# The value products of an attention round in five groups in place of nine

## What was changed

The table that places the value products is rewritten. Their number, their operands and their order among each other stay the same; only the score tiles after which they are issued differ. The part of a group that stood two tiles ahead of the rest now stands together with it.

```diff
-VALUES_AFTER = {7: [(0, 0)], 9: [(0, 1)], 11: [(1, 0), (7, 1)], 13: [(1, 1)], 15: [(2, 0), (6, 1)], 17: [(2, 1)],
-                19: [(5, 1), (3, 0)], 21: [(3, 1)], 23: [(4, 1)]}
+VALUES_AFTER = {9: [(0, 0), (0, 1)], 13: [(1, 0), (7, 1), (1, 1)], 17: [(2, 0), (6, 1), (2, 1)],
+                21: [(5, 1), (3, 0), (3, 1)], 23: [(4, 1)]}
```

## What the kernel has to compute

```python
scores = jnp.einsum('bhqd,bhkd->bhqk', q, k) / math.sqrt(D_HEAD)
causal = jnp.tril(jnp.ones((n, n), dtype=bool))
scores = jnp.where(causal[None, None], scores, -jnp.inf)
attn = jax.nn.softmax(scores, axis=-1)
out = jnp.einsum('bhqk,bhkd->bhqd', attn, v)
...
x = x + 0.5 * _L0_ffn_ref(_layernorm(x, axis=-1), ...)
x = x + _L0_attn_ref(_layernorm(x, axis=-1), ...)
x = x + 0.5 * _L0_ffn_ref(_layernorm(x, axis=-1), ...)
```

## Where the time went without the edit

| | |
|---|---|
| time, median of 3 runs | 687.15 us (686.66 to 687.42) |
| span of the profiled execution | 686.7 us |
| TensorE (PE) busy | 597.1 us, 87% |
| VectorE (DVE) busy | 490.1 us, 71% |
| ScalarE (ACT) busy | 413.9 us, 60% |
| GpSimd (POOL) busy | 311.1 us, 45% |

### One profiled run, no edit

How to read it: one execution, slowest core, us unless ns; L and a number is a source line. 1 busy time by engine, 2 the same in 40 slices (tenths; PEclk the granted TensorE clock), 3 DMA queues, 4 the chain that set the end, 5 groups by cost and what they waited for, 6 DMA issues and landing times. The chain is left out here.

```text
span 686.7 us, 13513 instructions
## 1 busy us (share of the span) xinstructions
PE 597.1 (87%) x3890; PEld 390.9 (57%) x3890; DVE 490.1 (71%) x998; ACT 413.9 (60%) x602; POOL 311.1 (45%) x466
## 2 busy tenths in 40 slices
PE   3688879778865999999999999999999787888887
PEld 2476668657744545444444454444445466766676
DVE  7889998888867066555566665555666699988884
ACT  3274443444142988888888888888888532333331
POOL 5345675477362343434344434343444444444452
PEclk9789999999996999999999999999999999999999
DMA  8522353444369123333232234332322234343333
GB/s 226 154 63 64 124 184 93 154 145 130 112 198 324 31 68 96 99 100 94 66 99 70 71 95 99 99 95 66 99 76 48 63 93 114 95 110 100 79 78 93
DMA packets 44979, 73.26 MB, mean 107 GB/s; under 512 B 8464, under 2 KB 19088, under 8 KB 44944
## 3 DMA queue, kind: packets, MB, share of 16 engines
q1 hardware_dynamic: 43216, 69.70, 36.8%
q10 hardware_dynamic: 1728, 3.15, 1.5%
HBM read 47.40 MB, written 25.43 MB: 106 GB/s over the span
## 5 line engine op out<-in xcount | busy, mean ns | idle before, releaser
L875 ACT ACTIVATE pr<-ps 128x1024 f32<-128x1024 f32 x288 | 275.6, 1027 | 40.9 <-PE ps L1500 32.7
L1482 PE MATMUL ps<-qz,kst 128*128 128x512 f32 (+2 forms) x768 | 181.9, 370 | 2.4 <-issue 2.4
L1482 PEld LDWEIGHTS ps<-qz,kst 128*128 128x128 f32 x768 | 120.9, 191 | 104.2 <-ACT pr L875 86.7
L699 POOL TENSOR_SCALAR_AFFINE_SELECT pr<-pr 128x256 f32<-128x256 f32 x224 | 103.3, 461 | 142.4 <-ACT pr L875 142.4
L1500 PE MATMUL ps<-pr,vv 128*32 128x512 f32 (+3 forms) x1536 | 153.2, 495 | 0.0
L773 ACT ACTIVATE tu<-ps 128x512 f32<-128x512 f32 x80 | 47.5, 593 | 99.5 <-PE ps L1312 97.8
L1229 DVE RECIPROCAL half<-half 128x1024 f32<-128x1024 f32 x15 | 98.3, 6552 | 0.5
L593 POOL TENSOR_TENSOR pr<-pr 128x512 f32<-128x512 f32 x64 | 81.8, 1287 | 37.0 <-DMA pr<-g_d 16.8
L1359 PE MATMUL ps<-w,pr 128*128 128x128 f32 x640 | 85.8, 283 | 9.3 <-POOL pr L593 9.2
L1359 PEld LDWEIGHTS ps<-w,pr 128*128 128x128 f32 x640 | 82.8, 199 | 16.0 <-POOL pr L593 8.5
L1222 DVE COPY half<-ps 128x512 f32<-128x512 f32 x16 | 11.0, 690 | 79.2 <-PE ps L1500 79.2
(11 more groups left out here) (135 smaller groups left out, 768.6 us busy)
## 6 DMA issues: line engine op xcount, KB each, us to landing
pr<-g_d SPq DMA_DIRECT2D x32, 512.0 KB, 6.5
v_d<-vst SPq DMA_DIRECT2D x32, 256.0 KB, 2.4
vv<-v_d SPq DMA_DIRECT2D x16, 512.0 KB, 3.4
qst<-qh_d SPq DMA_DIRECT2D x32, 128.0 KB, 2.6
kst<-kh_d SPq DMA_DIRECT2D x32, 128.0 KB, 3.1
m_d<-mrow SPq DMA_DIRECT2D x4, 512.0 KB, 6.4
qh_d<-rh SPq DMA_DIRECT2D x8, 256.0 KB, 2.0
ql_d<-rl SPq DMA_DIRECT2D x8, 256.0 KB, 2.3
```

Of the source, the lines that this page charges most:

```text
L699: pool.affine_select(out=blocks, in_=blocks, compare_op=ALU.is_ge, fill=0.0, base=0, pattern=[[0, 2], [1, P]], channel_multiplier=-1).then ...
L875: act.activation(pr[:, k % PROBS, :], psS[k % RING], ACT.Exp, scale=SCALE).then_inc(exp_done, 1)
L1482: ins = pe.matmul(psS[k % RING][:, c:c + n], kst[:, p, kb * P:(kb + 1) * P], qz[:, p, g, q:q + n], start=True, stop=True)
```

## Timing with the edit

The kernel now needs 3.1% more time.

The kernel after the change took 708.98 us (median of four runs, 708.32 to 710.4), the kernel before 686.9 us beside it. The ratio is 1.0306, with a 95% interval of 1.0273 to 1.034: slower by about 22 us.

What follows compares the result with a forecast made beforehand. A closed chain through ScalarE's exponentials and TensorE's products was to bound the stretches of four: 0.41 us more in each of three, about 1.26 us a round, 20 us in 16 rounds, so 707 us; range 697 to 712 us.

Steps and rivals of the forecast that it cites:

- chain: In each stretch of four: two exponentials, hop, last score tile, both value slots, release; 4.79 against 4.38 us.
- hop from ScalarE to TensorE: Between the second exponential's end and the last score tile: about 0.13 us.
- last score tile: The score tile ahead of the value slots, waiting for the second exponential: 0.62 us, half of the pair's 1.24.
- two value slots with the release: End of the chain: first slot about 0.9 us, second from its start to the released exponential 1.19 us.
- the wait for the residual add: Last round, before score tile 15: loses the value products that covered it, costing under 1 us.
- stretch of six exponentials: The fourth stretch of a round: 6.64 us by the chain against 6.61 before, nearly unchanged.
- The way to the other side: Last score's wait hidden, TensorE sets the pace: four alternations of about 0.3 us saved a round, 668 us; faster 0.08.

## Looking back

### Why the prediction was right

The change made the kernel 22 us slower, 708.98 us after 686.9; 707 us had been forecast, within 697 to 712. Some words first. A value slot is the value products that the kernel before issues at one place; a block is two value slots in a row; an alternation is TensorE's way from score products to value products and back. A stretch is the time from one wait of ScalarE for freed probability slots to the next: a round has three stretches of four exponentials and one of six.

**The main cause.** Score tiles have three places in PSUM, so the score of tile k waits for the exponential of tile k-3, and the value products of a group release the probability slots that the next exponentials need. With both value slots of a group behind four score tiles, these waits close into a chain: two exponentials (1.94 us), a hop from ScalarE to TensorE (0.05), the last score tile (0.67), both value slots (1.86), the release (0.19). That is 4.71 us, the measured length of the stretch, where TensorE's work without a gap took 4.36 us before. Moving the four blocks one score tile later, so that the chain holds a third exponential, lengthened that stretch to 5.61 us and the kernel to 765.36 us (one run); moving them and the single slot behind them one tile earlier gave 692.86 us. Number and size of the blocks were the same in all three, so it is where a block stands that set the time.

**The sum held, with errors that partly cancelled.** The forecast had 4.79 us for each stretch of four; 4.71 to 4.78 were measured. Its hop from ScalarE to TensorE was 0.13 us and measured 0.05; its last score tile was 0.62 and took 0.66 to 0.73; its two value slots with the release were 2.09 and took 2.05. A round was to grow by 1.26 us and grew by 1.28. Luck has a part in that: the forecast set all three stretches against 4.38 us, where one took 4.25 before, and this made up for chains that came out shorter.

Fifteen rounds, from the first released exponential of the first round to that of the last, took 294.00 us before (229.49 to 523.49) and 313.20 after (231.45 to 544.65), 19.2 more. The last round, from there to the last copy of its products, took 13.51 against 12.39 us, 1.1 more; the wait for the residual add in it, forecast at under 1 us, shows as 0.78 us of TensorE's idle time. The first exponentials of the first round took 0.45 more. The first exponential itself starts 1.5 us later (222.16 against 220.65), where nothing was changed; in the traces of the four other variants it starts at 221.8 to 223.1 us. No run looked into this part.

**Only the stretches of four pay.** The forecast left the stretch of six exponentials nearly unchanged, 6.64 us by the chain against 6.61 of TensorE's own work; it took 6.67. With only the block that closes the six put together the kernel took 689.29 us against 687.97, no difference clear of the noise; with only a block that closes four put together it took 693.53.

**The way to the other side had about the right price, and its condition failed.** The forecast named four alternations saved in a round, about 0.3 us each and 668 us for the kernel, as what could make it faster if the last score tile's wait were hidden. It showed no row for the 0.3 us, but the traces come near it. Two value slots apart take 1.00 us each from their start to the next score product, together 1.86, which saves 0.14 us. The score tiles beside an alternation get shorter too: before, two tiles between value slots start at 407.84 and 408.47 us and the next slot at 409.08, so they take 0.63 and 0.61; with the groups one tile earlier, tiles of the same shapes start at 414.37, 415.00 and 415.52, and the one with score tiles on both sides takes 0.52. That is about 0.1 at either end, and some 0.34 us for an alternation, an estimate, as no run has a whole stretch without a wait. None of it reached the time, for the last score tile's wait was not hidden: by that estimate TensorE's own work in the stretch of 4.71 us is about 4.0 us, and the chain set its length. The Trainium skill, TensorEngine Tiling (Array Packing), section Key Properties, says that changing the tiling mode drains TensorE. The 0.34 us agree in direction, though the trace doesn't tell the drain from the start of a weight load.

**What my chain lacked.** It spoke only of what stands ahead of a block. With the groups one tile earlier I expected 672 to 687 us and measured 692.86: ScalarE then waited for the score tile behind the block, and a stretch took 4.37 to 4.48 us. So a block of 1.86 us costs on both sides, whether the release or the next score tile ends the wait; by these rows one tile earlier is the better of the two places, but slower than the slots apart, 687.97 us. The Trainium skill, Perfetto Trace Analysis, section Optimization Strategy, says that the same gap, repeated on the engine that should be saturated, can mean that there isn't enough SBUF or PSUM for the next tile. The trace shows such a gap: TensorE's idle time of up to 0.18 us stands ahead of the last score tile of one stretch after the other, and it is a wait for a place in PSUM. But with the same three places and the slots apart TensorE had no gap, so the order of issue can close it as well. More places weren't tried: all eight parts of the kernel's PSUM tensor are in use, six for the scores and two for the products.

### What to carry to other kernels

When one in-order engine feeds two loops, don't judge a regrouping by the work it saves on that engine: follow the chain from a buffer's release through the engine's order back to the release, and compare its length with the engine's own work. In this kernel small pieces spread between the other loop's tiles kept both loops fed; a larger block has to fit into what the ring of buffers covers on either side of it. Where the chain is hardly longer than the engine's own work, as with six exponentials here (6.67 against 6.61 us), grouping costs next to nothing, but it gains nothing either.

### What the runs showed of the hardware

Taking an alternation between score products (128 x 128 weights) and value products (four of 128 x 32 side by side) away saves TensorE about 0.34 us by the estimate above, at a granted clock of 1.00: 0.14 on the value products and about 0.1 on the score tile at either end. From the end of an exponential, worked out from its mean duration, to the start of a waiting score product 0.05 us passed; from the start of the score product that follows a value block to the released exponential, 0.19 us. A matmul's modelled end can hide part of a wait: about 0.33 us by the starts of two products showed as 0.18 us of idle time.
